# Cross-attention scores from 64-row contractions in two row tiles of TensorE

## What was changed

Of the four matmuls of a group of tokens, each now contracts only the 64 rows of its own four heads: b = 0 rows 0 to 63, b = 1 rows 64 to 127, of both the queries and the keys. The rows left out are those in which the keys are zero. The columns, the output banks, the order and the semaphores stay as they were.

```diff
                     for b in range(2):
-                        self.ring.full.by(pe.matmul(ps[:, b, 0:HPB * KEYS], self.qT[:, h, i * P:(i + 1) * P],
-                                                    kz[:, h, b * HPB:(b + 1) * HPB, :].rearrange("p h k -> p (h k)"),
+                        rows = slice(b * HPB * DH, (b + 1) * HPB * DH)
+                        self.ring.full.by(pe.matmul(ps[:, b, 0:HPB * KEYS], self.qT[rows, h, i * P:(i + 1) * P],
+                                                    kz[rows, h, b * HPB:(b + 1) * HPB, :].rearrange("p h k -> p (h k)"),
                                                     start=True, stop=True))
```

## What the kernel has to compute

```python
q = proj(query, Wq)                      # (b, 16 heads, 1024, 16)
k = proj(key, Wk)                        # (b, 16 heads, 77, 16)
scores = jnp.einsum('bhqd,bhkd->bhqk', q, k) / jnp.sqrt(jnp.float32(DIM_K))
attn = jax.nn.softmax(scores, axis=-1)
x = jnp.einsum('bhqk,bhkd->bhqd', attn, v)
```

## Baseline

| | before |
|---|---|
| median of three runs | 2024.62 us |
| the profiled execution's own time | 2030.14 us |
| its span in the profile | 2028.3 us |
| PE busy | 1704.5 us (84%) |
| PE weight loads busy | 1441.3 us (71%) |
| DVE busy | 1255.8 us (62%) |
| ACT busy | 852.6 us (42%) |
| score matmuls (L327), PE busy, layer 0 and layer 1 | 38.6 and 39.2 us |

### One profiled run, no edit

How to read it: one execution, slowest core, us unless ns; L and a number is a source line. 1 busy time by engine, 2 the same in 40 slices (tenths; PEclk the granted TensorE clock), 3 DMA queues, 4 the chain that set the end, 5 groups by cost and what they waited for, 6 DMA issues and landing times. The chain is left out here.

```text
span 2028.3 us, 25033 instructions
## 1 busy us (share of the span) xinstructions
PE 1704.5 (84%) x7956; PEld 1441.3 (71%) x7956; DVE 1255.8 (62%) x2278; ACT 852.6 (42%) x1694; POOL 790.4 (39%) x481
## 2 busy tenths in 40 slices
PE   7889898999999997544448898988989889889897
PEld 6678787878787875333337777777778777677786
DVE  4354545555554645887896868878688796862110
ACT  1232323232332324323546565565655656542311
POOL 1110101011010101355876748667486675861000
PEclk9899999999999998666679999999999999999999
DMA  8100000000000001012242010101101010010000
GB/s 301 57 26 11 25 10 25 10 25 10 25 10 25 10 25 56 11 51 93 83 132 81 23 40 26 41 26 29 33 26 41 26 44 18 21 37 6 0 6 5
DMA packets 33793, 78.83 MB, mean 39 GB/s; under 512 B 6080, under 2 KB 15424, under 8 KB 31952
## 3 DMA queue, kind: packets, MB, share of 16 engines
q1 hardware_dynamic: 33744, 78.22, 11.6%
HBM read 68.74 MB, written 9.47 MB: 39 GB/s over the span
## 5 line engine op out<-in xcount | busy, mean ns | idle before, releaser
L287 PE MATMUL psum<-h,sb_f_h 128*128 128x256 f32 x2048 | 456.5, 384 | 28.4 <-DVE xmlp_p L391 16.3
L287 PEld LDWEIGHTS psum<-h,sb_f_h 128*128 128x128 f32 x2048 | 392.3, 192 | 88.1 <-DVE xmlp_p L391 14.5
L928 POOL TENSOR_TENSOR hc<-hs,cs 128x1024 f32<-128x1024 f32 x128 | 302.0, 2360 | 235.9 <-DVE hs L1182 223.8
L1182 DVE TENSOR_TENSOR_SCAN hs<-hs,h_carry,psum 128x256 f32<-128x256 f32 x512 | 340.6, 728 | 33.3 <-ACT hs L1494 17.8
L933 POOL TENSOR_TENSOR y<-y,hc 128x1024 f32<-128x1024 f32 x128 | 303.5, 2371 | 20.3 <-issue 20.3
L1494 ACT ACTIVATE hs<-dt,sb_v_alog 128x256 f32<-128x256 f32 x512 | 216.1, 496 | 18.8 <-POOL hc L928 15.4
L1525 ACT ACTIVATE h<-psum,sb_v_s 128x256 f32<-128x256 f32 x128 | 53.7, 470 | 272.4 <-PE psum L287 272.4
L1175 DVE TENSOR_TENSOR psum<-wdt,psum 128x1024 f32<-128x1024 f32 x128 | 156.5, 1223 | 14.3 <-issue 4.6
L287 PE MATMUL psum<-xmlp_xT,sb_f_w 128*128 128x256 f32 x512 | 121.3, 400 | 9.3 <-ACTq L276 8.2
L287 PEld LDWEIGHTS psum<-xmlp_xT,sb_f_w 128*128 128x128 f32 x512 | 102.0, 201 | 27.5 <-ACT xmlp_xT L270 7.2
L1073 DVE TENSOR_TENSOR xm<-xmoe_xT,rB 128x512 f32<-128x512 f32 x64 | 55.5, 891 | 91.7 <-ACTq L1391 55.1
(11 more groups left out here) (233 smaller groups left out, 3205.2 us busy)
## 6 DMA issues: line engine op xcount, KB each, us to landing
cs<-c_dram SPq DMA_DIRECT2D x64, 256.0 KB, 3.4
vz<-vz_dram SPq DMA_DIRECT2D x16, 640.0 KB, 5.0
kz<-kz_dram SPq DMA_DIRECT2D x16, 616.0 KB, 4.0
sb_f_h<-in_f_h SPq DMA_DIRECT2D x16, 512.0 KB, 6.4
sb_f_w<-in_f_w SPq DMA_DIRECT2D x3, 1024.0 KB, 9.1
vz_dram<-vz SPq DMA_DIRECT2D x4, 640.0 KB, 5.3
kz_dram<-kz SPq DMA_DIRECT2D x4, 616.0 KB, 2.9
x_in<-in_x SPq DMA_DIRECT2D x9, 256.0 KB, 2.7
```

The lines of the kernel that those rows point to most:

```text
L287: last = pe.matmul(ps[:, j * CH:(j + 1) * CH], w[:, k, m * P:(m + 1) * P], rhs[:, k, :], start=k == 0, stop=k == kt - 1)
L928: SM["hc"].by(pool.tensor_tensor(out=hc[:], in0=hs[:, n % HS], in1=cs[:, k % 2, n % 2].unsqueeze(1).to_broadcast([P, KI, CH]), op=ALU.mult))
L1182: ins = dve.tensor_tensor_scan(h[:, j, :], h[:, j, :], b_n[:, j, :], h_carry[:, j, n:n + 1], ALU.mult, ALU.add)
```

## A guess before measuring

TensorE was taken to bound both halves; 3.5 us in the first and 1.8 us in the second make 5.3 us, less 1.5 to 3 us for row-size changes, net about 3.5 off 2024.6: 2021 us, range 2016 to 2026.

## Measured

Slower: a run takes 0.77% more time than it did.

| | before | after |
|---|---|---|
| median of six runs | 2024.21 us | 2040.15 us |
| range of the six | 2021.96 to 2025.04 | 2034.63 to 2045.50 |
| profiled execution, own time / span | 2030.14 / 2028.3 us | 2034.63 / 2032.8 us |
| mean granted clock of TensorE, profiled | 0.929 | 0.921 |
| PE busy | 1704.5 us | 1692.8 us |

The change makes the kernel slower: the ratio of after to before is 1.0077, with a 95% interval of 1.0062 to 1.0092. The two profiled executions lie closer together than the medians. That of after is the fastest of its six; the slower ones ran at a still lower mean clock (2043.21 us at 0.913, 2039.48 us at 0.918). That of before, at 2030.14 us, is slower than the six of the table. So the two traces show 4.5 us of the 16 us between the medians.

A forecast was written before the change was run, and what follows sets the result against it.

The forecast's parts named there:

- two of the four score pairs of a layer-0 chunk are on the path: Layer 0's two score calls: two pairs per chunk count, the other eight passes hide behind VectorE; 16 x 0.22 = 3.5 us.
- the passes of a pair of matmuls A and B start in the order A1, A2, B1, B2: Each score pair: at best A2 and B1 overlap, three slots for four, saving 0.2 to 0.26 us per pair.
- changing the row size costs 0.2 us around a burst: Around score bursts: if changing row size costs 0.2 us, some 1.5 to 3 us of the gain come back in all.
- the first score call of layer 1 is worth nothing: Layer 1, first score call: no gain, because the next products wait 1.99 us for VectorE, busy with its scan.
- one pair a chunk is worth 0.22 us: Layer 1, second score call: VectorE waits 2.54 us for the scores, so one pair per chunk counts; 8 x 0.22 = 1.8 us.
- everything outside the score stretch keeps its speed: Rest of the kernel: unstated assumption; the prediction has no term for a change of speed there.
- The way to a slower kernel that the prediction named: Roughly 40 score bursts: nothing overlaps, each exposes 0.2 us; about 2032 us, or 2028 if half hides; chance of slower 0.12.

The follow-up runs named there:

- the first experiments: First batch of follow-up runs, four changed kernels, each beside its own runs of the kernel before, whose median was 2021.06 us over 24 runs.

## Afterwards

### Why the prediction missed

The prediction was 2021 us, 3.5 us faster, with a range of 2016 to 2026 us; measured were 2040.15 us against 2024.21 us, slower by 0.77% (0.62 to 0.92%).

The main cause is TensorE's granted clock. The change halves the rows times columns that pass through the array in the score stretch: the keys in the rows left out are zeros, but before the change they were multiplied all the same. Behind this lighter stretch the clock falls from 2.4 to 1.2 GHz for 3.4 us, and the products that run then take twice as long: eight passes 3.48 us instead of 1.72 us, a loss of 1.76 us, where the faster scores gain 0.80 us a chunk (5.32 us instead of 6.12 us in layer 0), less 0.10 us for the change of row size ahead of them. In the profiled executions this happened in five of the seven loop chunks of layer 0, in two of them for 6.8 us, against none before. From the first score of the first chunk to that of the eighth, layer 0 took 669.4 us instead of 662.9 us. An estimate from these numbers gives about the same: seven stretches of 3.4 us at 1.76 us are 12.3 us lost, and seven chunks at 0.70 us are 4.9 us gained, 7.4 us in all against the 6.5 us measured. In layer 1 the fall behind the first score call came in seven of seven chunks instead of three. Time at half clock rose from 288 us to 321 us, in the fastest run of the changed kernel; the runs around its median (2040 us) had a lower clock still, 0.917 to 0.918 against 0.921. The traces thus show 4.5 us of the loss of 16 us (2034.63 us against 2030.14 us, an execution of before that was slower than the six that were timed), and layer 0 with its 6.5 us more than makes up for that. That the rest has the same cause is likely from the clock of the other runs, but no trace of them is kept.

That it is the work in the array, and not the row tiles or the waits by themselves, the following kernels show:

- With the two matmuls of a pair on the same 64 rows, so that nothing overlaps (half of the scores are then computed from the wrong rows), bursts and waits began as before the change (2.34 us and 0.79 us), yet the clock fell for 6.8 us in each of seven chunks and the kernel took 2069.84 us against 2021.06 us.
- With 128-row matmuls on half the columns, so without row tiles, the clock fell behind the scores in seven of seven chunks of layer 0, and the kernel took 2032.16 us against 2024.01 us.
- With the row tiles kept and each pair issued twice, so that the array did the work of before, the clock stayed up behind the scores of layer 0 in all seven chunks (mean 0.930). The kernel took 2030.99 us against 2024.01 us, so 9 of the 16 us lost were back. Of the other 7 us, 3 are longer score stretches in layer 0; the place of the rest stays open.
- With other products put into the waits of layer 0, row tiles still cost 10 us (2031.74 us against 2021.94 us for the same order without them). This is less than 16 us, and in layer 0 the clock fell in three chunks instead of five, behind a later wait. In these two traces, then, the waits have a part in it: the same light scores brought the clock down less often when other products stood between them.

Point by point:

- Forecast: two of the four score pairs of a layer-0 chunk are on the path, as VectorE's subtractions pace the rest. Right. With the change the waits for VectorE grew from 0.80 and 0.64 us to 1.35 and 1.15 us, and the stretch got shorter by 0.37 us at the first pair and by 0.42 us at the last.
- Forecast: the passes of a pair of matmuls A and B start in the order A1, A2, B1, B2, so a pair saves 0.2 to 0.26 us. Wrong in size. The trace shows two passes starting together at 309.88 us and two more 0.36 us later: both tiles run side by side all the time, and the last four passes take 0.72 us instead of 1.14 us. The stretch saves 0.80 us a chunk where 0.44 us was forecast. The Trainium skill, TensorE: Matmul & The Clock Gate, section "Part 3: Packing small matmuls — row/col tiling", says that matmuls in different tiles of the array can run concurrently; the trace agrees.
- Forecast: changing the row size costs 0.2 us around a burst. Right: 0.10 us ahead and 0.11 us behind, in the kernel with each pair issued twice. What this takes off was put at 1.5 to 3 us in all; 5.3 us less that is 2.3 to 3.8 us, and the forecast took 3.5 us, near the upper end. The Trainium skill, TensorEngine Tiling (Array Packing), section "Key Properties", says that changing the tiling mode drains TensorE; the 0.10 and 0.11 us lost on the two sides fit that, though the trace does not show the drain itself.
- Forecast: the first score call of layer 1 is worth nothing. Right: 4.52 us from its start to the next product that waits for VectorE, and 4.54 us before.
- Forecast: at the second score call of layer 1, where VectorE waits for the scores, one pair a chunk is worth 0.22 us. Right in kind, too small: at full clock the stretch from the first score to the next products took 2.37 us instead of 2.87 us.
- Forecast, by silence: everything outside the score stretch keeps its speed. This is the step that failed and turned the sign. The sum has no term for TensorE's granted clock (0.929 on average before); it did not ask what less work in the array would do to it. The runs showed a clock of 0.921 down to 0.913, and 1.76 us lost on the products behind a lighter score stretch in each fall.
- The way to a slower kernel that the prediction named (no overlap, and 0.2 us exposed at each burst, 2028 to 2032 us) is not what happened: the overlap is full, and the time is 8 us above it.

The Trainium skill, TensorE: Matmul & The Clock Gate, section "Why this matters for your kernels", warns of idle gaps between bursts of matmuls. In these runs the length of the gaps alone does not decide: the clock fell with waits of 0.79 us, no longer than those before the change, where only the rows had been halved.

What stays open: the share of each layer. With the change in layer 0 alone the kernel lost 0.35% (0.15 to 0.56%), or 6 to 7 us of the 16; layer 1's part is had by difference of medians only, and the two profiled executions show no loss there (918.1 us after against 919.1 us before, from its first score burst in the loop to the end), though the clock falls behind its first score call in more chunks. Nor was it tried whether real work instead of a repeat, placed beside the row tiles, would keep the gain.

### What to carry to other kernels

In this kernel the zeros in a matmul cost TensorE time, but multiplying them also kept the array working. Where TensorE is the bound and its clock is at full speed, ask of every saving in the array whether the clock may fall behind the lighter stretch, and read the granted clock in windows of a few microseconds there. A burst that is followed by a wait for another engine has little to gain from being shorter, and here its shorter form went with a lower clock. Compare what a shortened stretch saves (here 0.80 us) with what one fall costs the dense work behind it (here 1.76 us) before making the change.

### What the hardware showed that was not expected

- Removing work can slow the kernel down through the clock: half of the score columns left out, 2032.16 us at 0.919 against 2024.01 us at 0.929 to 0.934.
- Busy time alone doesn't tell the clock: with 64 rows one matmul after another PE was busy 1.88 to 2.00 us of each 2 us from 313 to 319 us, at a granted clock of 0.50.
- Each fall at a burst in layer 0 lasted 3.4 us or twice that, and how many a run has varies: six runs of the changed kernel spread over 2034.63 to 2045.50 us with clocks of 0.921 down to 0.913, six of the kernel before over 3 us, though 24 runs of it beside the first experiments over 10 us (2018.65 to 2028.78 us).
- Two float32 matmuls on different 64 rows start together, pass by pass: 16 passes in row tiles take the 2.34 us that eight passes on the same 64 rows take.
